# One transfer per cached weight slab, and matmuls ordered by token tile in every slab

### What does this kernel compute?

```python
def block(x, w1, mask, w2, bias):            # x: (2, 8192, 4096) f32; w1, w2, mask: (4096, 4096)
    bm = mask.reshape(128, 32, 128, 32).sum(axis=(1, 3)) > 0      # 32x32 blocks
    w1m = w1 * repeat(repeat(bm, 32, 0), 32, 1)
    x = x + layernorm(einsum('bsk,nk->bsn', layernorm(x), w1m))
    x = x + layernorm(einsum('bsi,oi->bso', layernorm(x), sign(w2)) + bias)
    return x
```

### What does the change do?

In chunks 1 to 3 a slab is loaded by one transfer of 2 MB with one semaphore, where before it was four transfers of 512 KB with one semaphore each. The branch with `j` outermost is dropped: every slab waits for its whole load, and then runs all 16 slices of one tile `tt` before the next tile. The bank of a tile is handed to its eviction when the 16 matmuls of that tile in the second half are done. Chunk 0 is as before.

```diff
             else:
-                qmarks = []
+                res = {}
...
-                    for q in range(4):
-                        sn = "sQ%d_%d" % (su % 2, q)
-                        s.dma_start(buf[:, q * 2048:(q + 1) * 2048],
-                                    cm_d[layer][sl, :, q * 2048:(q + 1) * 2048]
-                                    ).then_inc(sem[sn], 16)
-                        cnt[sn] += 16
-                        qmarks.append((sn, cnt[sn]))
-                ready = qmarks
+                    sn = "sWs%d" % (su % 2)
+                    s.dma_start(buf[:, :], cm_d[layer][sl, :, :]
+                                ).then_inc(sem[sn], 16)
+                    cnt[sn] += 16
+                    res["m"] = (sn, cnt[sn])
+                ready = res["m"]
...
                 if not interleave:
-                    if not (isinstance(ready, list) and pre_tt is None
-                            and sl >= 4):
-                        wt_ready(t)
-                ins = None
-                if isinstance(ready, list) and pre_tt is None and sl >= 4:
-                    for tt in range(NT):
-                        if kh == 0:
-                            wt(t, ht_mark(tt))
-                            prev_use = nsl - 1
-                            if prev_use >= 0:
-                                wt(t, ev_at.get((prev_use, tt)))
...
+                    wt(t, ready)
+                for tt in range(NT):
+                    if interleave:
+                        pre_tt(t, tt)
+                        if tt == 0:
+                            wt(t, ready)
+                    if kh == 0:
+                        wt(t, ht_mark(tt))
+                        prev_use = nsl - 1
+                        if prev_use >= 0:
+                            wt(t, ev_at.get((prev_use, tt)))
...
                     for j in range(KTS):
-                        if j % 4 == 0:
-                            wt(t, ready[j // 4])
-                        for tt in range(NT):
...
-                            ins = t.matmul(acc_bank(use8, nsl, tt),
-                                           st_ap, mv_ap,
-                                           start=(kh == 0 and j == 0),
-                                           stop=(kh == 1 and j == KTS - 1))
-                            if kh == 1 and j == KTS - 1:
-                                mm_marks[tt] = inc(ins, "vMM", 1)
...
+                        ins = t.matmul(acc_bank(use8, nsl, tt),
+                                       st_ap, mv_ap,
+                                       start=(kh == 0 and j == 0),
+                                       stop=(kh == 1 and j == KTS - 1))
+                    if kh == 1 and tt < NT - 1:
+                        mm_marks[tt] = inc(ins, "vMM", 1)
                 if kh == 1:
+                    mm_marks[NT - 1] = inc(ins, "vMM", 1)
```

More of the change, by code:

```diff
@@ L34 @@
         "vW", "vW2", "vMM", "vEv", "vSd", "vTr", "vTe", "vNm", "vSt", "vAs",
-        "vDs", "vPs", "vMk", "vTp", "vBi", "vFi", "vFo", "vXf",
-        "sQ0_0", "sQ0_1", "sQ0_2", "sQ0_3", "sQ1_0", "sQ1_1", "sQ1_2", "sQ1_3"]
+        "vDs", "vPs", "vMk", "vTp", "vBi", "vFi", "vFo", "vXf"]
 def build():
@@ L434, in emit_slab_mm @@
             interleave = pre_tt is not None and c >= 1
[L436 to L441, removed]
             @blk.tensor
@@ L448, in _ @@
                 if not interleave:
-                    if not (isinstance(ready, list) and pre_tt is None
-                            and sl >= 4):
-                        wt_ready(t)
-                ins = None
-                if isinstance(ready, list) and pre_tt is None and sl >= 4:
-                    for tt in range(NT):
-                        if kh == 0:
-                            wt(t, ht_mark(tt))
-                            prev_use = nsl - 1
-                            if prev_use >= 0:
-                                wt(t, ev_at.get((prev_use, tt)))
-                            elif nsl == 0 and prev_ev[0] is not None:
-                                wt(t, prev_ev[0][tt])
-                    for j in range(KTS):
-                        if j % 4 == 0:
-                            wt(t, ready[j // 4])
-                        for tt in range(NT):
-                            st_ap = HT[:, (kh * KTS + j) * 512 + tt * 128:
-                                       (kh * KTS + j) * 512 + tt * 128 + 128]
-                            mv_ap = WSL[su % 2][:, j * 512:(j + 1) * 512]
-                            ins = t.matmul(acc_bank(use8, nsl, tt),
-                                           st_ap, mv_ap,
-                                           start=(kh == 0 and j == 0),
-                                           stop=(kh == 1 and j == KTS - 1))
-                            if kh == 1 and j == KTS - 1:
-                                mm_marks[tt] = inc(ins, "vMM", 1)
[L475 to L499, removed]
@@ new lines, in _ @@
+                    wt(t, ready)
[9 more added lines that the diff above has]
+                            wt(t, ev_at.get((prev_use, tt)))
+                        elif nsl == 0 and prev_ev[0] is not None:
+                            wt(t, prev_ev[0][tt])
+                    for j in range(KTS):
+                        st_ap = HT[:, (kh * KTS + j) * 512 + tt * 128:
+                                   (kh * KTS + j) * 512 + tt * 128 + 128]
+                        mv_ap = WSL[su % 2][:, j * 512:(j + 1) * 512]
+                        ins = t.matmul(acc_bank(use8, nsl, tt),
[4 more added lines that the diff above has]
+                        mm_marks[tt] = inc(ins, "vMM", 1)
```

### What did one profiled run look like?

One profiled execution on the slowest core, in us unless ns is written; L12 is line 12 of the kernel. 1 busy time (PEld: TensorE's weight loads), 2 busy tenths in 40 slices (PEclk: granted clock), 3 DMA queues, 4 the chain that ended last, 5 costly groups with the idle time before them and its releaser, 6 DMA issues.

```text
span 3527.6 us, 24829 instructions; the slowest of 8 cores (3484.9 to 3527.6 us)
## 1 busy us (share of the span) xinstructions
PE 2067.6 (59%) x9272; PEld 938.4 (27%) x9272; DVE 801.0 (23%) x1300; ACT 601.6 (17%) x460; POOL 343.1 (10%) x328
## 2 busy tenths in 40 slices
PE   1023222333515565666964996698489857865992
PEld 0011100111212222232432443243234333323441
DVE  0132212222430101042013123300412241022114
ACT  0110000000063333330015002101410020124000
POOL 4403443224000000000000000000000000000000
PEclk9986666666757777778996998799689978988996
DMA  3465556665627777744442443543334444432442
GB/s 120 145 213 169 208 183 220 213 196 179 209 81 236 225 237 224 256 153 168 142 143 96 144 167 123 187 140 123 133 122 151 143 155 155 143 131 84 143 141 98
DMA packets 114421, 573.19 MB, mean 162 GB/s; under 512 B 13408, under 2 KB 13424, under 8 KB 95872
## 3 DMA queue, kind: packets, MB, share of 16 engines
q1 hardware_dynamic: 95616, 377.53, 32.5%
q0 software_dynamic: 18688, 194.08, 15.8%
HBM read 470.86 MB, written 100.70 MB: 162 GB/s over the span
## 4 chain that ended last, share of the span: by engine, by line
PE 37%; DMA 28%; DVE 11%; ACT 11%; POOL 7%; issue 5%; SPq 0%; DVEq 0%; ACTq 0%; POOLq 0%
PE pmm L469 29%; DMA WST<-w2s 10%; DMA WST<-w1s 8%; PE pmm L492 7%; POOL MHI L251 6%; DMA OS<-mask 4%; DMA out<-OS 3%; DVE WSL L376 2%; ACT WSL L390 2%; DMA XS<-x 2%; ACT HS L757 2%; ACT HS L726 2%; DVE OS L805 2%; ACT HT L215 1%; DVE BNST L612 1%
## 5 line engine op out<-in xcount | busy, mean ns | idle before, releaser
L492 PE MATMUL pmm<-WSL,HT 128*128 128x512 bf16 x3584 | 910.9, 421 | 432.4 <-ACT WSL L390 199.9
L469 PE MATMUL pmm<-WSL,HT 128*128 128x512 bf16 x4608 | 1027.5, 386 | 84.7 <-ACT ARAW L520 48.6
L492 PEld LDWEIGHTS pmm<-WSL,HT 128*128 128x128 bf16 x3584 | 375.9, 106 | 957.8 <-issue 623.8
L469 PEld LDWEIGHTS pmm<-WSL,HT 128*128 128x128 bf16 x4608 | 454.8, 99 | 657.4 <-issue 137.6
L549 DVE TENSOR_TENSOR ARAW<-pmm,BIASF 128x512 bf16<-128x512 f32 x128 | 83.2, 687 | 962.5 <-PE pmm L492 517.7
L275 PE MATMUL ptB<-COLRED,P4T 128*4 128x512 bf16 x8 | 4.7, 586 | 499.6 <-ACT COLRED L265 499.6
L205 PE MATMUL ptA<-IDN,HS 128*128 128x128 bf16 x576 | 64.7, 302 | 356.3 <-ACT HS L757 244.6
L376 DVE TENSOR_TENSOR WSL<-WST,BTE 128x1024 bf16<-128x1024 f32 x128 | 155.3, 1224 | 212.6 <-DMA WST<-w1s 211.6
L530 DVE BATCH_NORM_STATS2 BNST<-ARAW 128x6 f32<-128x512 bf16 x96 | 59.3, 680 | 610.9 <-ACT ARAW L520 610.9
L390 ACT ACTIVATE WSL<-WST 128x1024 bf16<-128x1024 f32 x128 | 134.8, 1056 | 257.7 <-DMA WST<-w2s 257.5
L205 PEld LDWEIGHTS ptA<-IDN,HS 128*128 128x128 bf16 x576 | 56.7, 140 | 369.6 <-issue 368.9
(11 more groups left out here) (60 smaller groups left out, 936.7 us busy)
## 6 DMA issues: line engine op xcount, KB each, us to landing
WSL<-c1m SPq DMA_DIRECT2D x192, 512.0 KB, 6.2
WSL<-c2m SPq DMA_DIRECT2D x192, 512.0 KB, 6.1
WST<-w1s SPq DMA_DIRECT2D x128, 512.0 KB, 4.7
WST<-w2s SPq DMA_DIRECT2D x128, 512.0 KB, 4.7
XS<-x POOLq DMA_DIRECT2D x56, 1024.0 KB, 5.9
OS<-mask POOLq DMA_DIRECT2D x16, 2048.0 KB, 10.5
XP<-mask POOLq DMA_DIRECT2D x16, 2048.0 KB, 12.7
c1m<-WSL POOLq DMA_DIRECT2D x16, 2048.0 KB, 9.9
```

What stands on the lines that cost most here:

```text
L469: ins = t.matmul(acc_bank(use8, nsl, tt), st_ap, mv_ap, start=(kh == 0 and j == 0), stop=(kh == 1 and j == KTS - 1))
L492: ins = t.matmul(acc_bank(use8, nsl, tt), st_ap, mv_ap, start=(kh == 0 and j == 0), stop=(kh == 1 and j == KTS - 1))
```

### How long did it take before?

| what | value |
|---|---|
| median of 2 runs | 3535.3 us (3526.63 to 3543.96) |
| profiled execution, its own time | 3529.16 us |
| span of its slowest core (core 1) | 3527.6 us |
| spans of the 8 cores | 3484.9 to 3527.6 us |
| mean granted TensorE clock of core 1 | 0.812 of full speed |
| PE matmul busy | 2067.6 us (59% of the span) |
| DVE, ACT, POOL busy | 801.0, 601.6, 343.1 us |
| matmuls at L492 (`tt` outermost) | 3584, 910.9 us busy, 432.4 us idle just before them |
| matmuls at L469 (`j` outermost) | 4608, 1027.5 us busy, 84.7 us idle just before them |

### What was expected?

It took slabs 4 to 15 of chunks 1 to 3 as bound by TensorE, idle 84.7 us for evictions. 3535 - 85 (stops) - 10 (layer ends) + 10 (late loads) = 3450 us, range 3425 to 3500 us.

### What happened to the run time?

Run time went down by 3.6%.

| | before | after |
|---|---|---|
| median | 3532.63 us (10 runs) | 3409.04 us (11 runs) |
| ratio after / before | | 0.9643, 95% interval 0.9618 to 0.9668 |
| span of the slowest core, profiled execution | 3527.6 us | 3391.9 us |
| mean span of the six cores with every matmul recorded | 3507.1 us | 3376.0 us |

The kernel became 3.6% faster: 0.0357 of 3532.63 us are 126 us. Runs in which one die had a lower clock are in the medians' counts but not in the ratio.

The account below looks back on a forecast made before the run.

Parts of the forecast that it names:

- The stops: Slabs 4 to 15, chunks 1 to 3: nearly all of 84.7 us idle for evictions, at 36 stops, comes back.
- the step that failed: Slabs 4 to 15, chunks 1 to 3: matmuls take 217 ns each, 128 in 27.79 us, before the change.
- the order itself costs nothing: Matmuls with `tt` outermost run at the same rate, 104 in 22.61 us, 217 ns each.
- The late loads: Slab loads sharing queues with loads of `x` or output stores: some arrive late, 10 us allowed as a loss.
- the warned-of case: A large transfer takes about 16 us: 72 slabs wait 2 us each, 144 us, time about 3585 us; no separate chance.
- The ends of the layers: Six layer ends: three of four evictions leave the tail, some 1.8 us each, about 10 us gained.

### Why was the prediction wrong in size, and right in kind?

**The main cause.** The gain comes from the order of the matmuls; the single load added nothing that the timed runs could tell. With the old four loads and only the order changed the kernel took 3415.61 us, a ratio of 0.9627 to the 3539.71 us of the kernel before on the same chip, as much as the whole change gives (3409.04 us, 0.9643, 126 us); with the single load alone it took 3531.2 us (0.9991). With the tile outermost, a bank is evicted under the matmuls of the next tile. The 36 stops of TensorE are gone, 30 for four evictions in a row and 6 shorter ones before slab 4 for the last of four, and, in slabs 4 to 15, so are the matmuls at half the clock that came behind some of them.

**The stops: right.** The prediction expected nearly all of the 84.7 us back in which TensorE stood still for evictions in slabs 4 to 15. After the change no idle time before these matmuls is put down to those evictions on core 1. Counted from start to start, the stops were 90.5 us, a little more than the row of idle time: the trace shows the last matmul as busy for 379 ns, while a next one could have started 216 ns after it.

**The clock: the step that failed.** The prediction took the matmuls of slabs 4 to 15 to run at 217 ns throughout, from one timeline where 128 took 27.79 us, and said that the order itself costs nothing. The rate is indeed the same in both orders (13.97 and 13.98 us for a slab), but the stops themselves slowed matmuls, a term that the sum left out. Behind 80 of 180 long stops (30 on each of six cores) matmuls ran at 1.2 GHz instead of 2.4, on average 109 of 4608 on a core, some 23 us. This was shown by filling the stops with matmuls that nobody reads: the stops stayed, the longest matmul went from 634 to 379 ns, and the time fell by 20 to 35 us (ratio 0.9922). The trace of the kernel before had it in its rows, in part 5 of the page (busy us, mean ns, idle us):

```profile
L469 PE MATMUL pmm<-WSL,HT 128*128 128x512 bf16 x4608 | 1027.5, 386 | 84.7 <-ACT ARAW L520 48.6
```

and in the view of that line (duration in ns, min/median/max):

```profile
L469 PE MATMUL pmm<-WSL,HT x4608: 376/379/634, 1646.1 to 3463.9; 128*128 128x512 bf16 x192
```

4608 matmuls at 27.79 / 128 us are 1000 us, and the row said 1027.5 us busy, at a mean of 386 ns where the median was 379 ns. Those 27 us were there to be asked about, and a single stretch at full clock hid them.

The Trainium skill, TensorE: Matmul & The Clock Gate, section "A second HAM failure mode: psum-queue depth-cycling", tells of a kernel in which short idle times of TensorE between groups of matmuls, as they cycle through PSUM banks, make the clock go to and fro, with a median matmul of 379 ns at the full clock. The trace agrees: 379 ns median, and slow matmuls behind 80 of 180 stops.

**The late loads: an allowance that was not needed.** 10 us were set aside for loads that would arrive late. In slabs 4 to 15 no load was late in the trace after: on each of the six cores their matmuls ran at 13.81 us a slab without a stop. TensorE waits for a load only 3 times on core 1, 37.7 us against 34.7 us before, all in slabs 0 to 3. The 2 MB load was sized by a transfer of masks that took 10.5 us, and it takes 7.9 us, against 13.8 us for the slab that hides it. For the same reason the warned-of case, a load of 16 us in every slab and 3585 us in all, did not come about: the longest landing on core 1 was 17.6 us, but the median was 7.8 us and no steady wait came of it.

**The ends of the layers: near.** About 10 us were expected from evictions that leave the tail, and 7.6 us came: 2.1 us at the end of each first layer, 1.2 us at the very end, and nothing at the ends between chunks, where the first matmul on `WSL` was released by ACT's write of `HT` and not by an eviction.

**The sum.** 90.5 us of stops, 22.6 us of clock and 7.6 us of ends make 121 us of the 126 us timed. The prediction had 85 + 10 - 10 = 85 us and a range that began at 3425 us. Most of the miss is the clock's 23 us and the allowance of 10 us. The rest of the 126 us is not explained. In the two profiled executions the spans differ by 131.1 us on average; of that, 5.2 us lie ahead of chunk 1, which the change doesn't touch, and 5.3 us in slabs 0 to 3 apart from the stops before slab 4 (12.3 - 7.0). The trace of the single load alone has a mean span 10.4 us shorter without a time that differs, so this much can be chance. One part of it may not be: in slab 2 of layer 0, behind which TensorE waits for a load, the two traces with the single load (the whole change, and the load alone) are 2.7 and 5.3 us shorter over three chunks than the one before, and the three others with four loads are 0.1 to 0.7 us longer. So small a gain of the load lies within the interval of the timed runs (0.9957 to 1.0024); it is neither shown nor ruled out.

### What carries over to other kernels?

When several accumulators finish together, their evictions in a row become a stop of TensorE; let each finish by itself, so that all evictions but the last lie under other matmuls, and when the first is written again it has long been free. A stop can cost more than its length: compare count times the best matmul with the busy time of the row, and a mean with its median, before a stretch is taken to run at the full clock. A load in pieces gained nothing here, where the whole arrives in time, in 7.9 us of the 13.8 us available.

### What did the runs show of the hardware?

- Stops with some 2.2 to 3.04 us of idle time lowered TensorE's clock on 80 of 180 occasions, and stops of about 1 us on none of 216. When it happened, mostly seven to nine matmuls in a row were slowed (76 of 80), most of them to 1.2 GHz. Matmuls that nobody reads kept the clock up in the same stops: none of the 180 was followed by a slow matmul.
- ACT loaded its table (1.28 us) ahead of each row of evictions, and only once TensorE had finished the first bank. With four evictions of 0.52 us behind it, the stop in layer 0 was 3.04 us against 2.2 us in layer 1, where DVE evicts. The order of the matmuls hid the table load too. The timeline of the kernel before, on core 1:

```profile
1673.33 1.28 ACT L520 ACT_TABLE_LOAD   x1 [27.47 <-PE pmm L469]
...
1674.63 2.07 ACT L520 ACTIVATE ARAW<-pmm 128x512 bf16<-128x512 f32 x4
```

- The number of packets in the load queue, 95,616 before and 54,144 after for the same 377.5 MB, had no measurable effect on the time: a ratio of 0.9991 (0.9957 to 1.0024) with the single load alone.
